# Sums of a linear attention moved from SBUF to a PSUM bank

### Which function is being tuned?

```python
x1 = x + layernorm(attention(layernorm(x)))
# attention, for each head; q, k, v are (256, 8)
q = exp(q); k = exp(k)
kv  = cumsum(k[:, :, None] * v[:, None, :], axis=tokens)
k1  = cumsum(k, axis=tokens)
num = einsum('sD,sDd->sd', q, kv)          # sum over e (here D)
den = sum(q * k1, axis=-1)
out = num / den ;  return out @ Wo.T + bo
# then x1 + layernorm(slot_mixture(layernorm(x1)))
```

### What was edited?

`numden` in SBUF goes; its place is `ND`, a view of 288 elements a partition in the PSUM bank WB1. The reduction writes it, and the own term, the reciprocal and the division read it there. TensorE's three waits for the bank ahead of the transposes of `att` move to VectorE, ahead of the reduction.

```diff
-        numden = sb("numden", [P, NC, HD + 1, NH])
+        ND = WB[:, 1, 0:NC * (HD + 1) * NH].rearrange("p (c f h) -> p c f h", c=NC, h=NH)
...
             def att_transpose(n):
                 after(pe, att_ready, n)
-                after(pe, xnT_hi_ready, n - 1)
-                after(pe, xnT_lo_ready, n - 1)
-                after(pe, v_copied, n + 1)
...
             def attention(n, u):
                 for k in range(UN):
                     after(dve, prod_ready[k], n)
-                dve.tensor_reduce(numden[:, :, :, :], prod[u][:, :, :].rearrange("p c (f e) -> p c f e", e=HD),
+
+                after(dve, xnT_hi_ready, n - 1)
+                after(dve, xnT_lo_ready, n - 1)
+                after(dve, v_copied, n + 1)
+                dve.tensor_reduce(ND.rearrange("p c f h -> p c (f h)"),
+                                  prod[u][:, :, :].rearrange("p c (f e) -> p c f e", e=HD),
                                   AX.X, ALU.add).then_inc(summed, 1)
                 after(dve, summed, n)
                 after(dve, own_ready, n)
-                dve.tensor_tensor(numden[:, 1, :, :], numden[:, 1, :, :], own[u][:, :, :], ALU.add)\
+                dve.tensor_tensor(ND[:, 1, :, :], ND[:, 1, :, :], own[u][:, :, :], ALU.add)\
                     .then_inc(own_added, 1)
                 after(dve, own_added, n)
-                dve.reciprocal(den_inv[:, :, :], numden[:, :, HD, :]).then_inc(den_ready, 1)
+                dve.reciprocal(den_inv[:, :, :], ND[:, :, HD, :]).then_inc(den_ready, 1)
                 after(dve, den_ready, n)
                 after(dve, att_T, n - 1)
-                dve.tensor_tensor(att[:, :, :].rearrange("p c (d h) -> p c d h", h=NH), numden[:, :, 0:HD, :],
+                dve.tensor_tensor(att[:, :, :].rearrange("p c (d h) -> p c d h", h=NH), ND[:, :, 0:HD, :],
                                   den_inv[:, :, :].rearrange("p c (o h) -> p c o h", o=1)
                                   .broadcast_to((P, NC, HD, NH)), ALU.mult).then_inc(att_ready, 1)
```

### What does the profiler show before the change?

The page is one execution under the profiler, slowest core; times in us unless marked ns, Lnnn a source line. Parts: engine busy times, 40 slices in busy tenths (PEclk is TensorE's granted clock), DMA queues, the critical chain, the costliest instruction groups (busy, mean ns, idle before and its releaser), DMA issues.

```text
span 717.1 us, 12986 instructions
## 1 busy us (share of the span) xinstructions
PE 610.6 (85%) x4136; PEld 534.7 (75%) x4136; DVE 546.9 (76%) x929; ACT 447.8 (62%) x1065; POOL 495.5 (69%) x500
## 2 busy tenths in 40 slices
PE   1457888998888889988888899888888898888986
PEld 1236677787877778878777788787777797877875
DVE  6866878778778887787888877787888877868631
ACT  2233666676666666766666667665666666666765
POOL 4986677877677778777777787777777867775100
PEclk9999999999999999999999999999999999999999
DMA  3000000000000000000000000000000000000000
GB/s 95 8 15 16 7 15 10 23 23 23 23 22 17 16 16 24 23 23 23 21 17 16 16 23 23 22 24 19 20 15 17 23 23 23 16 23 8 9 9 16
DMA packets 16838, 14.44 MB, mean 20 GB/s; under 512 B 2850, under 2 KB 16644, under 8 KB 16772
## 3 DMA queue, kind: packets, MB, share of 16 engines
q1 hardware_dynamic: 14708, 12.76, 5.9%
q10 hardware_dynamic: 2064, 0.86, 0.5%
HBM read 5.25 MB, written 4.19 MB: 13 GB/s over the span
## 4 chain that ended last, share of the span: by engine, by line
PE 60%; DVE 26%; POOL 5%; issue 4%; ACT 3%; DMA 0%; SPq 0%; POOLq 0%; DVEq 0%; ACTq 0%
PE HB L711 15%; DVE numden L923 11%; DVE att L933 10%; PE LA L693 8%; PE LA L722 8%; PE LA L673 4%; PE WB L626 3%; PE WB L560 3%; PE HB L701 2%; PE WB L644 2%; DVE numden L927 2%; PE WB L643 2%; PE LB L682 2%; PE WB L592 2%; PE WB L561 2%
## 5 line engine op out<-in xcount | busy, mean ns | idle before, releaser
L711 PE MATMUL HB<-w_c,hid 128*128 128x128 f32 x1024 | 128.8, 281 | 0.8 <-ACT hid L409 0.8
L308 POOL TENSOR_TENSOR kv<-E 128x1024 f32<-128x1024 f32 x32 | 68.5, 2140 | 85.2 <-ACT E L402 85.1
L711 PEld LDWEIGHTS HB<-w_c,hid 128*128 128x128 f32 x1024 | 126.3, 198 | 1.2 <-issue 1.2
L907 DVE TENSOR_TENSOR prod<-WB,E 128x1024 f32<-128x1024 f32 (+1 forms) x96 | 90.7, 945 | 7.7 <-PE WB L644 6.9
L409 ACT ACTIVATE hid<-HB 128x512 f32<-128x512 f32 x128 | 76.5, 598 | 32.0 <-PE HB L562 28.4
L316 POOL TENSOR_TENSOR kv_lo<-kv,kv_hi 128x1152 fp32r<-128x1152 f32 x32 | 85.8, 2682 | 0.0
L923 DVE TENSOR_REDUCE numden<-prod 128x288 f32<-128x2304 f32 x32 | 81.4, 2543 | 0.1
L369 POOL TENSOR_TENSOR kv<-kv,kv_prev 128x1024 f32<-128x1024 f32 x32 | 76.6, 2393 | 0.0
L933 DVE TENSOR_TENSOR att<-numden,den_inv 128x256 f32<-128x256 f32 x32 | 74.8, 2338 | 1.1
L592 PE MATMUL WB<-ident,att 128*128 128x128 f32 x64 | 15.5, 327 | 63.4 <-DVE att L933 63.4
L308 POOL TENSOR_TENSOR kv_prev<-prev 128x1024 f32<-128x1024 f32 x32 | 68.2, 2132 | 0.5 <-DMA prev<-E 0.4
(11 more groups left out here) (133 smaller groups left out, 1637.4 us busy)
## 6 DMA issues: line engine op xcount, KB each, us to landing
X<-in_L_attn_x_dram SPq DMA_DIRECT2D x32, 128.0 KB, 2.1
out_dram<-res SPq DMA_DIRECT2D x32, 128.0 KB, 1.9
prev<-E SPq DMA_DIRECT2D x32, 112.0 KB, 2.1
w_in<-in_L_ffn_w_dram ACTq DMA_DIRECT2D x2, 256.0 KB, 4.2
prev<-E SPq DMA_DIRECT2D x32, 15.0 KB, 2.1
se_in<-n_L_ffn_slot_embeds_dram ACTq DMA_DIRECT2D x1, 256.0 KB, 3.3
w_in<-in_L_attn_Wq_dram SPq DMA_DIRECT2D x1, 64.0 KB, 2.4
w_in<-in_L_attn_Wk_dram SPq DMA_DIRECT2D x1, 64.0 KB, 2.2
```

Of the source, the lines that this page charges most:

```text
L308: return pool.tensor_tensor(dst.rearrange("p (d h e) -> p d h e", d=HD, h=NH), k.rearrange("p (o h e) -> p o h e", o=1, h=NH).broadcast_to ...
L711: last = pe.matmul(PR[:, j, :], hid[:, f, j * P:(j + 1) * P], w2_c[:, f, :], start=(f == 0), stop=(f == FJ - 1))
L907: dve.tensor_tensor(prod[u][:, :, d0 * DIM:d1 * DIM].rearrange("p c (d f) -> p c d f", d=g), WB[:, k % 2, 0:g * DIM].rearrange("p (o d f) ...
```

### How long did it take before?

| | before |
|---|---|
| time, median of 3 | 718.55 us (716.29 to 719.03) |
| the profiled execution's own time | 718.82 us |
| its span | 717.1 us, granted TensorE clock 0.981 |
| TensorE matmul busy | 610.6 us (85%) |
| VectorE busy | 546.9 us (76%) |
| GpSimd busy | 495.5 us (69%) |
| ScalarE busy | 447.8 us (62%) |
| chain that ended last | PE 60%, DVE 26%, POOL 5%, issue 4%, ACT 3% |
| TensorE busy from 362.95 to 383.02 us | 18.13 of 20.07 us |
| idle on GpSimd before L308 (kv from E), until ScalarE has E | 85.1 us over 32 times |

### Did it help?

The kernel now needs 9.6% less time.

The changed kernel takes 648.38 us (647.14 to 651.24, four runs) against 718.03 us before, a ratio of 0.904 (95% interval 0.900 to 0.908). The profiled execution took 647.14 us.

A forecast was written before the change was run, and what follows sets the result against it. The prediction took TensorE to set the pace of nearly all of each step, its one real stop being the wait for att. 31 waits of 1.94 us, 60 us, off 718.5 gave 658 us, within 648 to 670.

The forecast's parts named there:

- The main cause: Division into att on VectorE: 1.9 us is a wait for GpSimd, gone with one operand in PSUM; falls to about 0.43 us.
- Its price on the path: TensorE's wait for att in each step: 1.94 us comes off, 31 times, 60 us in all.
- The new wait ahead of the reduction: VectorE's reduction must now wait for the end of xnT_lo, which it had overlapped by 0.08 us.
- The cap: Att would be ready before the logits end, so the gain stops at TensorE's own wait, 1.94 us a step.
- With nothing given back: Over the whole run: none of the 60 us is lost again elsewhere; slower had a chance of 0.02.
- its sum: Over the whole run: 31 x 1.94 = 60 us off 718.5, giving 658 us.

### Why the forecast of 658 us came close, and what it left out

**The main cause, as forecast.** It was said that the division into att waited for GpSimd because both of its inputs lay in SBUF, and would fall from 2.34 to about 0.43 us with one in PSUM. It fell to 424 ns, while GpSimd's kv_lo subtraction runs across it. With nothing but the 32 reciprocals a partition put into PSUM and the sums left in SBUF, the division took 421 ns and the kernel 647.2 us against 648.4 for the full change. So it is not the place of the sums, in the title of the change, that pays: it is that one input of the division left SBUF. With the inputs left in SBUF and GpSimd's subtraction cut into two instructions, the division's mean was 1201 ns and the kernel took 672.0 us: the division waits until the GpSimd instruction under way has ended. The last division of the kernel before, with both inputs in SBUF and GpSimd idle, took 0.42 us, so it takes both, the two inputs and GpSimd at work. The Trainium skill, "SBUF — State Buffer", section "Who interferes with whom", says that a VectorE instruction with two SBUF inputs contends with a GpSimd instruction that reads SBUF, and calls the port pair that the two engines share an exclusive lock. The traces here agree, with means of 2338, 1201 and 424 ns for the same division.

**Its price on the path.** The forecast took 1.94 us off each of 31 steps, 60 us, capped by TensorE's own wait for att. Regular steps went from 20.07 to 18.18 us, 1.89 off. The new wait ahead of the reduction was put at 0.08 us, the overlap with xnT_lo (VectorE's subtraction just ahead of it); the reduction now starts 0.23 us behind the end of xnT_lo, so the change is 0.31 us. Att is therefore ready at 327.79 us in one regular step and TensorE starts on it at 327.85, about when the matmuls ahead of it (the logits) end; it had been forecast 0.3 us ahead of that. The cap held nearly in full: TensorE's matmuls wait 5.2 us for att over the run, 3.3 of them for the first element, where they had waited 63.4.

**"With nothing given back" was right, but something more was given.** The step of the forecast that failed is its sum, 31 times the pause and no more: it took a pause on TensorE as costing its own length, and put the clock at nothing. In the kernel before, eight steps of the steady state took 21.5 us in place of 20.07, 11.7 us together. In one of them TensorE's granted clock is 0.50 from 327.5 to 330.7 us, right behind a pause of 2.05 us; that is the lower of its two levels, 1.2 GHz in place of 2.4. After the change, no pause over 0.4 us and no such step is left between the third reduction and the last. Two runs tie the one to the other. With 14 idle transposes in TensorE's pause, and the division as slow as ever, the kernel before took 705.4 us in place of 717.5, and every step from the fifth to the last but one took 20.07 to 20.20 us. With the changed kernel's division made late by a 1.83 us reduction on VectorE, the clock fell again (0.53 for 3.2 us behind the pause), eleven of 28 steps took 21.5 us, and the kernel 721.4 us. The Trainium skill, "TensorE: Matmul & The Clock Gate", section "HAM oscillation — how this bites in real kernels", tells of a matmul kernel whose waits between bursts let the clock fall, so that the next burst begins slow. These two runs agree, and with shorter waits: that kernel waits some 3 to 5 us, while here pauses of 1.75 to 2.05 us were enough, in some of the steps.

The 71.7 us between the profiled executions (spans of 717.1 and 645.4 us) are made up of 57.2 us of pauses (28 x 1.90, with 1.9 and 2.0 in the steps beside these), 11.7 of the eight long steps and 4.5 of the slow start below, less 1.7 us at the two ends. The pauses alone bear out the forecast of 60. That the measured 648.4 us still fell inside the range of 648 to 670 us, by 0.4 us, was luck: no term of the forecast stood for the other 16 us.

The row was to be had beforehand: a granted clock of 0.981 over the run, and windows from step to step. The forecast looked at one regular step and multiplied it.

**The slow start.** The step from the second reduction to the third took 23.65 us before and 17.25 after, 4.5 us more than the pause of 1.9 us explains. Before, TensorE is at half speed in most of it. The clock's own row does not tell: the windows print 1.00 there, but no clock is on record ahead of 71.4 us. The durations of the same matmuls do (start us, us, line; the second pair is of regular speed, later in the same trace):

```profile
65.02 1.72 PE LA L673 x8
...
67.50 3.78 PE LA L693 x16
...
333.96 0.88 PE LA L673 x8
...
336.63 1.79 PE LA L693 x16
```

With the 14 idle transposes, where this step's division is as slow (2.76 us) but the clock is at 1.00 from 56.7 us on, the same step took 19.29 us, 4.4 less than before. So nearly all of the 4.5 us are the slow clock's. How long the slow start lasts is another matter: with the reciprocals alone in PSUM, where the division is as fast as after the change, the steps at this place took 19.57 and 19.25 us at granted clocks of 0.68 and 0.92. Whether the change shortens the slow start, or the executions that were profiled differ in it by chance, stays open.

### What carries over to other kernels?

Where a VectorE instruction takes several times as long as others of its size, and ends just behind a GpSimd instruction, suspect that it waits for it, and look at whether both inputs are in SBUF. Here one input in PSUM, and a very small one, freed it (424 ns in place of 2338), and shorter GpSimd instructions bounded the wait (1201 ns). A pause of two microseconds on a TensorE that sets the pace cost more than its length here: list the steps one by one and compare their granted clocks before multiplying one step by their number; here the long steps alone were 12 of some 70 us.

### What did the runs show of the hardware that was not expected?

- Pauses of 1.75 to 2.05 us, one in each step of 20 us, were followed by half the clock for at least 3.2 us, but only every second to fourth time: in eight of 28 steady steps of the kernel before, and in eleven where a needless reduction made the fast division late, although its pauses are no longer (61.0 us in all against 63.4). What picks out these steps is open. Pauses of some 0.4 to 0.9 us a step (14.0 us in all with the idle transposes, 26.9 with GpSimd's subtraction in two) were not followed by it in the steady state.
- Needless matmuls in a pause made the kernel 12 us faster (705.4 us against 717.5).
- A reduction that waits by semaphore for the VectorE instruction just ahead of it starts 0.23 us behind its end; without the wait, it started 0.08 us ahead of that end. Not every such wait costs this much: the own term, which waits in the same way for the reduction ahead of it, starts 0.03 us behind its end.
- GpSimd's subtraction of 1152 elements takes 2.67 to 2.71 us whether the division waits for it or runs beside it; in two halves it takes 3.05 us.
